# Attention: VectorE computes the exponentials of 352 of every 5472 score columns, and both query halves are summed in one PSUM bank

**Trace summary.** How to read it: one execution, slowest core, us unless ns; L and a number is a source line. 1 busy time by engine, 2 the same in 40 slices (tenths; PEclk the granted TensorE clock), 3 DMA queues, 4 the chain that set the end, 5 groups by cost and what they waited for, 6 DMA issues and landing times. The chain is left out here.

```text
span 2251.7 us, 71787 instructions; the slowest of 8 cores (2226.0 to 2251.7 us)
## 1 busy us (share of the span) xinstructions
PE 1892.7 (84%) x32352; PEld 1353.9 (60%) x32352; DVE 1327.4 (59%) x1322; ACT 1625.5 (72%) x2231; POOL 720.8 (32%) x413
## 2 busy tenths in 40 slices
PE   7789889546999898999889683888888888879998
PEld 4589744325777776777777561443444444438998
DVE  7887387995999899999989484000000000026765
ACT  5965456656989888887856055999999999962222
POOL 0000000005999999999989222000000000000000
PEclk8899988557999999999999896999999999998999
DMA  3000143326453536454553413000000000012220
GB/s 113 1 15 31 49 169 105 107 97 159 105 125 101 129 101 142 117 137 119 131 134 87 158 61 113 27 27 27 27 27 27 27 27 24 26 40 91 76 95 30
DMA packets 111715, 180.45 MB, mean 80 GB/s; under 512 B 16328, under 2 KB 74968, under 8 KB 109040
## 3 DMA queue, kind: packets, MB, share of 16 engines
q1 hardware_dynamic: 111408, 175.86, 27.5%
HBM read 121.98 MB, written 52.96 MB: 78 GB/s over the span
## 5 line engine op out<-in xcount | busy, mean ns | idle before, releaser
L1364 POOL TENSOR_TENSOR s_hc<-s_h,s_crep 128x768 f32<-128x768 f32 x384 | 688.8, 1864 | 29.6 <-DVE s_h L1395 28.5
L1975 ACT ACTIVATE s_probs<-s_ps 128x1536 f32<-128x1536 f32 (+1 forms) x512 | 616.4, 1412 | 12.3 <-PE s_ps L2031 12.2
L1395 DVE TENSOR_TENSOR_SCAN s_h<-s_decay,s_carry,s_ps 128x768 f32<-128x768 f32 x256 | 441.6, 1793 | 31.9 <-PE s_ps L1226 29.4
L1226 PE MATMUL s_ps<-s_diag,s_duT 128*32 128x128 f32 x13824 | 414.7, 277 | 53.5 <-issue 34.3
L1226 PEld LDWEIGHTS s_ps<-s_diag,s_duT 128*32 128x32 f32 x13824 | 395.0, 112 | 88.1 <-issue 75.8
L1337 ACT ACTIVATE s_decay<-s_delta,s_rates 128x768 f32<-128x768 f32 x384 | 357.2, 931 | 99.0 <-DVE s_h L1395 87.2
L2047 PE MATMUL s_ps<-s_probs,vaug 128*3 128x288 f32 (+7 forms) x6912 | 390.6, 335 | 0.0
L1999 DVE COPY s_y<-s_ps 128x288 f32<-128x288 f32 x64 | 29.3, 458 | 571.5 <-PE s_ps L2047 571.5
L2023 PE MATMUL s_ps<-s_q,s_k 21*128 21x288 bf16 (+8 forms) x3456 | 201.0, 250 | 82.8 <-ACT s_probs L1975 71.5
L2023 PEld LDWEIGHTS s_ps<-s_q,s_k 21*128 21x128 bf16 x3456 | 97.3, 93 | 286.9 <-ACT s_probs L1975 201.8
L1395 DVE TENSOR_TENSOR_SCAN s_h<-s_decay,s_ps 128x768 f32<-128x768 f32 x128 | 214.6, 1735 | 19.5 <-PE s_ps L1226 15.2
(11 more groups left out here) (236 smaller groups left out, 2536.1 us busy)
## 6 DMA issues: line engine op xcount, KB each, us to landing
s_delta<-delta SPq DMA_DIRECT2D x92, 384.0 KB, 4.8
expert_raw<-in_W_dram SPq DMA_DIRECT2D x16, 1024.0 KB, 7.6
s_k<-kparts SPq DMA_DIRECT2D x128, 81.0 KB
u<-s_u SPq DMA_DIRECT2D x8, 1152.0 KB, 4.3
delta<-s_big SPq DMA_DIRECT2D x8, 1152.0 KB, 4.3
duT<-xpad SPq DMA_DIRECT2D x16, 576.0 KB, 3.7
s_duT<-duT SPq DMA_DIRECT2D x24, 384.0 KB, 4.4
s_crep<-bc SPq DMA_DIRECT2D x96, 96.0 KB, 3.3
```

The source lines that it names most:

```text
L1226: last = nc.tensor.matmul(drive(n)[STRIP * s:STRIP * (s + 1), k * P:(k + 1) * P], duT[:, q % 3, k, STRIP * g:STRIP * (g + 1)], diag[:, dia ...
L1364: pool.tensor_tensor(hc[:, n % RING, :], h[:, n % RING, :], crep[:, m, :], ALU.mult).then_inc(weighted, 1)
L1395: dve.tensor_tensor_scan(h[:, n % RING, :], decay[:, n % DECAYS, :], drive(n), before, ALU.mult, ALU.add).then_inc(scanned, 1)
L1975: act.activation(probs[:, n % PROBS, :, 0:width], ps[:, at:at + UNIT_BANKS, 0:width], ACT.Exp, scale=HEAD_DIM ** -0.5).then_inc(probs_done, 1)
```

**Timings so far.**

| | before |
|---|---|
| median of 3 runs | 2255.32 us (2247.39 to 2265.72) |
| profiled execution, its own time | 2253.75 us |
| span of its slowest core (core 7) | 2251.7 us |
| spans of the 8 cores | 2226.0 to 2251.7 us |
| busy over the whole span, core 7 | PE 84%, ACT 72%, DVE 59%, POOL 32% |
| first to last exponential of the attention | starts at 1388.1 to 2004.1 us |
| busy in that stage, 1600 to 1700 us | PE 87.95%, ACT 100.00%, DVE 5.22% |

**Task.**

```python
# x: (2, 2304, 256); head size 2, so 128 heads
q, k, v = split(x @ w_qkv.T)
q, k = rmsnorm(heads(q), qn_w), rmsnorm(heads(k), kn_w)
att = einsum('bhtd,bhsd->bhts', q, k) * float32(1 / sqrt(2))
att = where(causal, att, -1e30)
att = softmax(att, axis=-1)
y = einsum('bhts,bhsd->bhtd', att, heads(v))
return y.transpose(0, 2, 1, 3).reshape(B, T, C) @ w_proj.T
```

**Modification.** Pieces are packed anew: three of the 288-column pieces are cut in two, so there are 30 pieces in ten full banks of 512 columns and one bank of 352. The ten banks of the four heads make 14 units (twelve of three banks, two of two) for ScalarE. The 352 columns of each of the four heads go one after the other through PSUM bank 7. VectorE reads them with a `tensor_scalar` that scales and clamps them, and computes 2 to that power itself over the 1408 columns of the gang together: nine instructions from SBUF to SBUF (rounding, the fraction, the exponent's bits, a polynomial of fifth degree). TensorE makes these scores a gang ahead, after units 5, 7, 9 and 11. Bank 7 is free for this because both query halves now accumulate in bank 6: the sums of the second half go first, with six output rows whose last three are the wanted ones, and those of the first half then start over in rows 0 to 2. So the copy of the sums is one instruction per gang, and the next gang's first sum waits for it. The split of the first expert's weights is cut in four and moved behind gangs 2 to 5.

```diff
--- before.py
+++ after.py
@@ -1709,6 +1713,7 @@
             step = Chain(dve, dve_step)
             step.mark(dve.memset(eps[:, 0:1], 1e-5))
             step(dve.memset(eps[:, 1:2], 1e-6))
+            step.mark(dve.memset(vpadded[:, 0:VALUE], 0.0))
             step(dve.memset(vaug[:, :, :, HEAD_DIM:HEAD_DIM + 1], 1.0))
 
@@ -1807,10 +1812,15 @@
     full = [(k, OWN_HALF, OWN_HALF) for k in range(KEY_TILES)]
     high = [(k + KEY_TILES, OWN_HALF + q0, n) for k, q0, n in low]
 
-    bins = [[low[0], low[2]], [full[0], high[2]], [full[1], low[3], low[8]], [full[2], high[3], high[8]],
-            [full[3], low[4], low[7]], [full[4], high[4], high[7]], [full[5], low[5], low[6]],
-            [full[6], high[5], high[6]], [low[1], high[1]], [full[7]], [full[8]], [high[0]]]
-    assert sorted(p for b in bins for p in b) == sorted(low + full + high)
+    def cut(piece, at):
+        k, q0, n = piece
+        return (k, q0, at), (k, q0 + at, n - at)
+
+    full5, full6, full7 = cut(full[5], 256), cut(full[6], 96), cut(full[7], 224)
+    bins = [[full[0], high[2]], [full[1], full7[0]], [full[2], high[3], high[8]], [full[3], high[4], high[7]],
+            [full[4], high[5], full6[0]], [high[0], full6[1], full5[1]], [high[1], full5[0]],
+            [high[6], low[4], low[5], low[6], low[8]], [low[0], low[2]], [low[1], low[3], low[7]], [full[8], full7[1]]]
+    assert sorted(p for b in bins for p in b) == sorted([*low, *full[0:5], *full5, *full6, *full7, full[8], *high])
     placed = []
     for pieces in bins:
         at = [sum(p[2] for p in pieces[:i]) for i in range(len(pieces))]
@@ -1821,39 +1831,42 @@
 BINS = attention_bins()
 
 
+APART = len(BINS) - 1
 WIDTH_OF = [sum(p[2] for p in b) for b in BINS]
...
+APART_WIDTH = WIDTH_OF[APART]
+assert all(width == BANK for width in WIDTH_OF[:APART])
+assert all(q0 != PICKED * kt for kt, q0, _, _ in BINS[APART])
+BANKS_OF = [(u, i) for u in range(APART) for i in range(GANG)]
+SIZES = 2 * (6 * [UNIT_BANKS] + [2])
+assert sum(SIZES) == len(BANKS_OF) and len(SIZES) % 2 == 0
+UNITS = [BANKS_OF[end - size:end] for size, end in zip(SIZES, itertools.accumulate(SIZES))]
+UNIT_OF = {bank: n for n, unit in enumerate(UNITS) for bank in unit}
+BANK_IN = {bank: b for unit in UNITS for b, bank in enumerate(unit)}
+
+
+APART_AT = (5, 7, 9, 11)
+APART_SUMS = 12
+FIRST_UNIT = [min(UNIT_OF[u, i] for i in range(GANG)) for u in range(APART)]
+LAST_UNIT = [max(UNIT_OF[u, i] for i in range(GANG)) for u in range(APART)]
+READY = [at + 2 for at in LAST_UNIT] + [APART_SUMS]
+
+LATE, EARLY = (sorted(((u, j) for u in range(len(BINS)) for j in range(len(BINS[u])) if BINS[u][j][1] // OWN_HALF == half),
+                      key=lambda p: (READY[p[0]], p)) for half in range(2))
+LATE.sort(key=lambda p: (BINS[p[0]][p[1]][2] != OWN_HALF, READY[p[0]], p))
+PIECES = EARLY + LATE
+assert all(BINS[u][j][2] == OWN_HALF for u, j in (EARLY[0], LATE[0]))
+NEEDS = [READY[u] for u, _ in EARLY] + [max(READY[u], READY[LATE[0][0]]) for u, _ in LATE]
 
 
 def sums_plan():
 
 
-    ends = list(itertools.accumulate(WIDTHS * 3))
...
+    ends = list(itertools.accumulate(SIZES * 3))
+    work, room = sum(WIDTH_OF), sum(SIZES) - 2 * UNIT_BANKS
     done, plan = 0, []
-    for u, j in PIECES:
+    for (u, j), need in zip(PIECES, NEEDS):
         at = bisect_unit(ends, ends[LAG - 1] + done * room / work)
-        plan.append(max(at, LAST_UNIT[u] + 2))
+        plan.append(max(at, need))
         done += BINS[u][j][2]
     assert plan == sorted(plan)
     return plan
@@ -1866,7 +1879,17 @@
 LAG = 3
 SUMS_AT = sums_plan()
 
-PROBS = max(at - FIRST_UNIT[u] for (u, _), at in zip(PIECES, SUMS_AT)) + 1
+PROBS = max(at - FIRST_UNIT[u] for (u, _), at in zip(PIECES, SUMS_AT) if u != APART) + 1
+assert SUMS_AT[-1] < len(UNITS) + LAG - 1
+
+
+LOG2_E = 1.4426950408889634
+
+EXP_FLOOR = -127.0
+EXP_ROUND = 1.5 * 2 ** 23
+
+EXP_TERMS = (1.0000001192092896, -0.6931469440460205, 0.24022120237350464, -0.05550713092088699,
+             0.009675540961325169, -0.0013276472454890609)
 
 
@@ -1899,7 +1922,11 @@
             return ctx.enter_context(nc.semaphore("s6_" + name))
 
         Y_BANK = 2 * UNIT_BANKS
+        APART_BANK = Y_BANK + 1
         PER = len(UNITS)
+        SPLIT_PARTS = 4
+        STEPS = 8
+        READ_AFTER, READ_AFTER_FIRST, COPY_AFTER = (6, 7, 8, 8), (1, 4, 5, 6), 4
 
         q = sb("q", [P, 2, OWN], BF16)
         k = sb("k", [P, 2, TOKENS], BF16)
@@ -1911,14 +1938,20 @@
 
         later = sb("later", [P, P], BF16)
         eye = sb("eye", [P, PICKED], BF16)
-        y = sb("y", [P, 2, OWN])
+        y = sb("y", [P, 2, OWN_HALF])
+
+        power = sb("power", [P, 2, GANG, APART_WIDTH])
+        exponent = sb("exponent", [P, GANG, APART_WIDTH])
+        apart = sb("apart", [P, GANG, APART_WIDTH])
         ps = ctx.enter_context(nc.psum_tensor("s6_ps", [P, 8, BANK], FP32))
         heads_in = [sem("heads_in0"), sem("heads_in1")]
         y_out = [sem("y_out0"), sem("y_out1")]
         mask_in, k_padded, cleared = sem("mask_in"), sem("k_padded"), sem("cleared")
...
@@ -1952,13 +1985,14 @@
             for gang in range(GANGS):
                 if gang + 2 < GANGS:
                     load(gang + 2)
-                sp.wait_ge(y_copied, 2 * (gang + 1))
-                for r in range(HEAD_DIM + 1):
-
-                    sp.dma_start(ysums[GANG * gang:GANG * (gang + 1), r, :], y[r::32, gang % 2, :]
-                                 ).then_inc(y_out[gang % 2], 16)
+                sp.wait_ge(y_copied, gang + 1)
+                for half in range(2):
+                    for r in range(VALUE):
+
+                        sp.dma_start(ysums[GANG * gang:GANG * (gang + 1), r, half * OWN_HALF:(half + 1) * OWN_HALF],
+                                     y[half * VALUE + r::32, gang % 2, :]).then_inc(y_out[gang % 2], 16)
             for s in range(2):
-                sp.wait_ge(y_out[s], 16 * (HEAD_DIM + 1) * GANGS // 2)
+                sp.wait_ge(y_out[s], 16 * 2 * VALUE * GANGS // 2)
 
         @block.gpsimd
         def _(pool):
@@ -1968,41 +2002,101 @@
         @block.scalar
         def _(act):
             for n in range(GANGS * PER):
-                width = WIDTHS[n % PER]
+                size = SIZES[n % PER]
 
                 act.wait_ge(scores_done, n + 1)
                 at = UNIT_BANKS * (n % 2)
-                act.activation(probs[:, n % PROBS, :, 0:width], ps[:, at:at + UNIT_BANKS, 0:width], ACT.Exp,
+                act.activation(probs[:, n % PROBS, 0:size, :], ps[:, at:at + size, :], ACT.Exp,
                                scale=HEAD_DIM ** -0.5).then_inc(probs_done, 1)
 
         @block.vector
         def _(dve):
-            for j in range(2):
-                dve.memset(ps[:, Y_BANK + j, :], 0.0).then_inc(cleared, 1)
-            dve.wait_ge(cleared, 2)
+            dve.memset(ps[:, Y_BANK, :], 0.0).then_inc(cleared, 1)
+            dve.wait_ge(cleared, 1)
             dve.wait_ge(mask_in, 48)
             dve.tensor_copy(eye[:, :], eye_raw[:, :]).then_inc(later_done, 1)
             dve.wait_ge(mask_mm, 1)
             dve.tensor_scalar(later[:, :], ps[:, 0, 0:P], 1.0, -HIDDEN_KEY, ALU.subtract, ALU.mult).then_inc(later_done, 1)
 
-            dve.wait_ge(expert_in, 32)
-            dve.tensor_scalar(whigh[:, 0, :].bitcast(FP32R), wraw[:, :], 1.0, None, ALU.mult).then_inc(expert_split, 1)
-            dve.wait_ge(expert_split, 1)
-            dve.tensor_tensor(wlow[:, 0, :].bitcast(FP32R), wraw[:, :], whigh[:, 0, :], ALU.subtract).then_inc(expert_split, 1)
-            for gang in range(GANGS):
+            def split_expert(part):
+
+                cols = slice(part * EXPERT_HALF * 2 // SPLIT_PARTS, (part + 1) * EXPERT_HALF * 2 // SPLIT_PARTS)
+                dve.wait_ge(expert_in, 32)
+                dve.tensor_scalar(whigh[:, 0, cols].bitcast(FP32R), wraw[:, cols], 1.0, None,
+                                  ALU.mult).then_inc(expert_split, 1)
+                dve.wait_ge(expert_split, 2 * part + 1)
+                dve.tensor_tensor(wlow[:, 0, cols].bitcast(FP32R), wraw[:, cols], whigh[:, 0, cols],
+                                  ALU.subtract).then_inc(expert_split, 1)
+
+            def read_apart(gang, i):
+
+                if gang >= 2 and i == 0:
+
+                    dve.wait_ge(exp_step, STEPS * (gang - 1))
+                dve.wait_ge(apart_mm, GANG * gang + i + 1)
+                dve.tensor_scalar(power[:, gang % 2, i, :], ps[:, APART_BANK, 0:APART_WIDTH], LOG2_E * HEAD_DIM ** -0.5,
+                                  EXP_FLOOR, ALU.mult, ALU.max).then_inc(apart_read, 1)
+
+            def exp_apart(gang, n):
+
+                x, e, out = (v.rearrange("p i c -> p (i c)") for v in (power[:, gang % 2, :, :], exponent[:, :, :],
+                                                                       apart[:, :, :]))
+                if n == 0:
+                    dve.wait_ge(apart_read, GANG * (gang + 1))
+                    if gang:
+
+                        dve.wait_ge(apart_done, gang)
```

(131 more changed lines are left out.)

**Outcome.** About level: a run takes 0.44% less time than it did.

| | before | after |
|---|---|---|
| median of the runs | 2256.07 us (20 runs) | 2243.45 us (20 runs) |
| ratio after / before | | 0.9956, 95% interval 0.9936 to 0.9975 |
| profiled execution, its own time | 2253.75 us | 2244.93 us |
| span of its slowest core | 2251.7 us (core 7) | 2243.0 us (core 6) |
| first to last start of an exponential, mean of 8 cores | 616.7 us | 606.2 us |

The change makes the kernel about 10 us faster (0.44%). Each ratio is to executions of the kernel before on the same chip.

A forecast was written before the change was run, and what follows sets the result against it. ScalarE's exponentials were taken as the bound, falling from 19.3 to 17.9 us a gang; with 0.4 us lost to TensorE and the copy, 18.35 us, saving 0.9 a gang, 29 us of 2255: 2226 us, range 2208 to 2256.

The forecast's parts named there:

- ScalarE sets the pace, and 1408 columns fewer save 1.35 us a gang, 43 us: In the attention, ScalarE's exponentials set the pace at 19.3 us a gang; fewer columns and instructions bring 17.9, saving 43 us.
- VectorE fits with 15 to 16 us a gang: VectorE's new reads and exponential instructions plus one copy take 15 to 16 us a gang with waits, fitting with little to spare.
- TensorE gets level with ScalarE, 17.5 to 17.9 us a gang: In the attention, TensorE goes from 16.9 us busy a gang to 17.5 to 17.9; 0.4 us a gang expected lost.
- The 0.6 to 1 us a gang: Estimated TensorE cost per gang of three more pieces and four score groups run one head after another in one bank.
- The wait for the one bank of sums: At each gang's end TensorE waits for a copy that can stand behind a 1.7 us VectorE instruction; part of the 0.4 us.
- the slow case: TensorE bounds at 17.9 us and waits 2.1 us a gang for the copy: 20.0 us, 2279 us; over 1% slower 0.13.
- Time behind the attention: After the attention, the expert layer waits for the exponentials, so time saved in the attention is saved at the end.

**Why the prediction was wrong.**

The prediction was 2226 us with a range of 2208 to 2256; the median was 2243.45 us, and the ratio of 0.9956 (0.9936 to 0.9975) to the kernel before is about 10 us where 29 were forecast. The direction was right, the size was not.

The main cause of the small gain is TensorE's fixed order of work, which makes it late for ScalarE at two places in a gang. At one, 928 columns of sums stand behind a single unit. At the other, TensorE needs the next gang's heads before their load is done. Two edits of the changed kernel show it. The first spreads the first query half's sums behind three units (416, 512 and 512 columns) instead of two (928 and 512); the second gives q and k a third buffer, so that the heads are loaded a gang earlier. With both, the kernel took 2229.88 us, 0.9897 (0.9857 to 0.9936) of the kernel before, with VectorE's work and TensorE's 30 pieces unchanged, and ScalarE did not stop for the last 359 of 448 units.

What became of the gain, in means over the 8 cores for the attention (616.7 us before, 606.2 after, from the first to the last start of an exponential):

| term | us | shown by |
|---|---|---|
| ScalarE's own pace, 19.25 to 17.95 us a gang, 32 gangs | -42 | with both edits ScalarE never stopped in 359 units, 460.24 us |
| a burst of sums in every gang, 0.49 us a gang | +16 | with a third buffer for q and k alone every steady gang took 18.44 us with one idle time of 0.37 us; with the sums spread as well 17.95 us |
| wait for the next gang's heads, and the lower clock behind it | +11 | a third buffer for q and k alone took the attention from 606.2 to 595.4 us |
| the rest, mostly the first gangs | +5 | what is left of 606.2 us, not measured by itself |
| from the last exponential to the end of the kernel, 248.1 to 251.3 us | +3 | the two traces |

The first two losses are 27 of the 42 us, counted by where ScalarE lost them. Taking both away gained less, 19.1 us of attention (606.2 to 587.1): 10.8 from the third buffer and 8.3 from spreading the sums after it. The remaining 8 went into new stops in the first seven gangs, where TensorE, no longer held up by the burst, waits for VectorE. With both edits and VectorE's exponential cut to an eighth of its columns, which leaves part of the computation out, the attention took 576.1 us, 11.0 less, and the kernel 0.9839 (0.9802 to 0.9877) of the kernel before.

Point by point:

- **ScalarE sets the pace, and 1408 columns fewer save 1.35 us a gang, 43 us.** Right as its pace without stops, which was 17.95 us a gang where 17.9 was forecast.
- **VectorE fits with 15 to 16 us a gang.** Right: 14.9 us of work. It slowed no steady gang: with its instructions cut to an eighth, on top of both edits, the steady gang was 17.96 us instead of 17.95. It did hold TensorE up in the first gangs, which the forecast left out.
- **TensorE gets level with ScalarE, 17.5 to 17.9 us a gang, and this and the copy of the sums together cost 0.4 us a gang.** This is the step that failed, in its size and in its mechanism. The 0.6 to 1 us a gang that the new pieces and score groups were to add did not appear in TensorE's busy time: it was 16.9 us a gang before and 16.7 us with both edits, 93% from 1505 to 1945 us, while ScalarE was 100% busy. What was lost against ScalarE's own pace is 1.0 us a gang (606.2 / 32 = 18.94 us against 17.95), and not by a full engine. It was a mean that was weighed, and not the order. Most of the time was lost at two single places: 928 columns of sums behind one unit, 1.76 us of matmuls where a unit lasts 1.34 us, with an idle 0.91 us one unit earlier; and the score group behind a gang's sixth unit, which needs heads whose eight transfers were issued only from that gang's first unit on, over 4 us. Together these cost about 0.83 us a gang.
- **The wait for the one bank of sums.** It was put down as an open cost of every gang, and in the slow case as 2.1 us a gang; it is 3.0 us in the whole attention, in four waits, all of them in the first gangs, and the same on all eight cores. The single bank does put all of the first half's sums behind the second half's, at the end of the gang. The burst comes from packing them behind two units: spread over three, in the same single bank, it is gone.
- **The head load and the clock.** Neither was in the forecast, though the diff shows scores made a gang ahead from two buffers. After a wait of 0.94 us for k the granted clock was 0.77 and 0.75 over the next 7 us, and that gang took 20.32 us instead of 18.43; a gang with a wait of 0.82 us and the clock at 1.00 took 18.82. The Trainium skill, "TensorE: Matmul & The Clock Gate", section "HAM oscillation — how this bites in real kernels", describes a loop in which TensorE waits for a DMA in every round and then works at the lower clock. The trace agrees in the order of the two, but the waits here are shorter than the page's, and only some were followed by the lower clock. On one core of the changed kernel (core 4) the mean granted clock was 0.92 in four gangs and 1.00 in every other one from the third to the last but one. These four took 20.1 to 21.0 us, together 8 us more than at 18.44 us, and the other 25 together less than 5 us more, so on this core most of the loss came in the gangs with the lower clock. How the 11 us divide between wait and clock over all cores was not separated.
- **Time behind the attention.** The forecast took it as unchanged. It grew by 3.2 us. The trace of one core shows part of it: the copy goes out in six transfers instead of three, 3.19 us of issue instead of 1.57, and more of the last sums is still to be done when the last exponential starts.

Spreading the sums alone made the kernel slower (1.0052, 1.0013 to 1.0092; the attention took 621.5 us), which was not expected: TensorE then reached the missing heads earlier, its waits for them grew from 33.4 to 57.3 us on one core (matmuls and weight loads counted together) and as clearly on the other seven, and the mean granted clock in the attention fell from 0.98 to 1.00 to 0.93 to 0.98. The same edit with the third buffer made it faster, 587.1 against 595.4 us of attention. That ScalarE waits less at one place is a gain only when the next wait doesn't take it up.

**What to carry to other kernels.**

When one engine is fed by another in a fixed order with two buffers, weigh each step of that order against one unit of the consumer, and not the averages: here an engine at 90% on average was 0.37 us late in every round, since one step held 1.76 us of sums and the step before it none. When a change makes work "one round ahead", look at when the load of its inputs is issued: here a depth of buffers that was enough before was one short after. And mend such waits together before judging one of them, as one mended alone can come out slower.

**What the hardware did that was not expected.**

Exponentials of 1536 columns are 1.47 us long on average in the profile of the changed kernel, but back to back follow each other every 1.34 us, and those of 1024 columns (1.06 us long) every 0.92 us. With one idle time of 0.37 us the gang lost 0.49, so a stop of ScalarE cost about 0.1 us more than its idle row says.

A short wait of TensorE was sometimes followed by the lower clock and sometimes not: a wait of 0.94 us by 7 us at a granted clock of 0.75 to 0.77, one of 0.82 us on the same core by a stretch at 1.00, and with the sums spread one of 1.49 us on another core by a stretch at 1.00 (1610.8 to 1620 us). TensorE's waits for ScalarE, up to 0.9 us in a gang, left the clock at 1.00 through the body of the attention on all eight cores when q and k had a third buffer. What decides between the two cases stays open.
